# Expert loop of a mixture of experts: the next tile's layer 1 between a tile's two layers, and b2 in the rows of w2

### What is the reference?

```python
x = x + cross_attention(layernorm(x), ctx)            # unchanged
# feed-forward with self-attention, then:
hn2 = layernorm(x) * ln2_g + ln2_b                    # 4096 tokens x 256
logits = hn2 @ gate_w + gate_b                        # 8 experts
idx = argmax(logits)                                  # one expert per token
mid = relu(hn2 @ w1[e] + b1[e])                       # 256 -> 1024
y = mid @ w2[e] + b2[e]                               # 1024 -> 256
out = x + y[idx]
```

### What does the change do?

PE now does, in the step of tile n: layer 1 of tile n+1, the transpose of tile n+2, layer 2 of tile n. VectorE does mid of tile n, then the residual sum and the row numbers of n+2 (which wait for w2 of tile n), then the output of tile n-1. GpSimd issues w1 of n+2, rows of n+2, w2 of n+1, and the scatter of n-1. b2 is appended to the rows of w2, so its own gather is gone.

```diff
-        w2s = sb("w2s", [P, 2, FT, DM])
-        b2s = sb("b2s", [P, 2, DM])
+        w2s = sb("w2s", [P, 2, FT + 1, DM])
...
-            def tile(j, q, more):
-
-                dve.wait_ge(rows_in[q], reads(j, 16, 16))
-                dve.wait_ge(b2_in[q], reads(j, 16, 16))
-                freed(dve, ot_ready[q], j, 2)
-                v.tensor_tensor(resb[:, q, :], rows[:, q, DM:2 * DM], b2s[:, q, :], ALU.add)\
-                 .then_inc(resb_ready[q], 1)
+            def put_out(j, q):
+                dve.wait_ge(l2_full[q], reads(j, 1, 1))
+                freed(dve, scattered[q], j, 16)
+                v.tensor_scalar(sid[:, q, :], rec[:, bass.ds(2 * j + q, 1), 0], 0.0, None, ALU.add)\
+                 .then_inc(ot_ready[q], 1)
+                dve.wait_ge(resb_ready[q], reads(j, 1, 1))
+                v.tensor_tensor(ot[:, q, :], EO[q][:, 0:DM], resb[:, q, :], ALU.add).then_inc(ot_ready[q], 1)
+
+            def tile(j, q, n):
 
                 dve.wait_ge(l1_full[q], reads(j, 2, 2))
...
-                if more:
+                dve.wait_ge(rows_in[q], reads(j, 16, 16))
+                dve.wait_ge(w2_in[q], reads(j, 16, 16))
+                freed(dve, ot_ready[q], j, 2)
+                v.tensor_tensor(resb[:, q, :], rows[:, q, DM:2 * DM], w2s[:, q, FT, :], ALU.add)\
+                 .then_inc(resb_ready[q], 1)
+                if n is None or n + 2 < ETILES:
                     dve.wait_ge(w1_in[q], reads(j, 16, 16))
-                    dve.wait_ge(w2_in[q], reads(j, 16, 16))
                     v.tensor_scalar(gix[:, q, :], rec[:, bass.ds(2 * j + q + 2, 1), :].rearrange("p a c -> p (a c)"),
                                     0.0, None, ALU.add).then_inc(gix_ready[q], 2)
...
+                if n != 0:
+                    put_out(j - 1 + q, 1 - q)
...
-                if not last:
-                    turn(j + q, 1 - q)
+
+            def layer2(j, q):
                 pe.wait_ge(w2_in[q], reads(j, 16, 16))
                 pe.wait_ge(mid_act[q], reads(j, 1, 1))
+                pe.wait_ge(mid_dve[q], reads(j, 1, 1))
                 freed(pe, ot_ready[q], j, 2)
                 for f in range(FT):
-                    if f == FT // 2:
-                        pe.wait_ge(mid_dve[q], reads(j, 1, 1))
...
+            def tile(j, q, n):
+                if n is None or n + 1 < ETILES:
+                    layer1(j + q, 1 - q)
+                if n is None or n + 2 < ETILES:
+                    turn(j + 1, q)
+                layer2(j, q)
...
-            def tile(j, q, more):
-                if more:
-                    pool.wait_ge(turned[q], reads(j, 1, 1))
-                    pool.wait_ge(resb_ready[q], reads(j, 1, 1))
-                    fetch_rows(j + 1, q)
-
-                    pool.wait_ge(l1_full[q], reads(j, 2, 2))
-                    pool.wait_ge(mid_act[q], reads(j, 1, 1))
-                    pool.wait_ge(mid_dve[q], reads(j, 1, 1))
-                    fetch_w1(j + 1, q)
-                    pool.wait_ge(l2_full[q], reads(j, 1, 1))
-                    fetch_w2(j + 1, q)
-                pool.wait_ge(ot_ready[q], reads(j, 2, 2))
...
+            def tile(j, q, n):
+                if n is None or n + 2 < ETILES:
+                    pool.wait_ge(l1_full[q], reads(j, 2, 2))
+                    pool.wait_ge(mid_act[q], reads(j, 1, 1))
+                    pool.wait_ge(mid_dve[q], reads(j, 1, 1))
+                    pool.wait_ge(gix_ready[q], reads(j + 1, 2, 2))
+                    fetch_w1(j + 1, q)
                     pool.wait_ge(turned[q], reads(j, 1, 1))
                     pool.wait_ge(resb_ready[q], reads(j, 1, 1))
                     fetch_rows(j + 1, q)
+                if n is None or 0 < n < ETILES - 1:
+                    pool.wait_ge(l2_full[1 - q], reads(j - 1 + q, 1, 1))
+                    fetch_w2(j + q, 1 - q)
+                if n != 0:
+                    scatter(j - 1 + q, 1 - q)
```

More of the change, by code:

```diff
@@ L221 @@
 W1COLS = KT * FF + FT
+W2COLS = FT * DM + DM
 DCON = {}
@@ L236, in program @@
 def program(nc, x, ctxT, maskb, wqT, wk, wv, wo, cols, fwq, fwk, fwv, fwo, bo, gate_w, gate_b,
-            w1b, w2t, b2, ident_in, dcon_in, out):
+            w1b, w2b, ident_in, dcon_in, out):
     ctx = ExitStack()
@@ L402, in program @@
         gix_ready = pair("gix_ready")
-        rows_in, w1_in, w2_in, b2_in = pair("rows_in"), pair("w1_in"), pair("w2_in"), pair("b2_in")
+        rows_in, w1_in, w2_in = pair("rows_in"), pair("w1_in"), pair("w2_in")
         turned, turned_out = pair("turned"), pair("turned_out")
@@ L1463, in tiles @@
         def tiles(eng, step):
[L1465 to L1470, removed]
+            full = (ETILES - 3) // 2
+            for n in range(4):
+                step(n // 2, n % 2, n)
+            with eng.Fori(2, full) as j:
+                step(j, 0, None)
+                step(j, 1, None)
             for n in range(2 * full, ETILES):
-                step(n // 2, n % 2, n + 2 < ETILES)
+                step(n // 2, n % 2, n)
         block = ctx.enter_context(nc.Block())
@@ L1579, in tile @@
                 ins.then_inc(mid_dve[q], 1)
-                if more:
+                dve.wait_ge(rows_in[q], reads(j, 16, 16))
[4 more added lines that the diff above has]
+                if n is None or n + 2 < ETILES:
                     dve.wait_ge(w1_in[q], reads(j, 16, 16))
-                    dve.wait_ge(w2_in[q], reads(j, 16, 16))
                     v.tensor_scalar(gix[:, q, :], rec[:, bass.ds(2 * j + q + 2, 1), :].rearrange("p a c -> p (a c)"),
                                     0.0, None, ALU.add).then_inc(gix_ready[q], 2)
[L1586 to L1591, removed]
+                if n != 0:
+                    put_out(j - 1 + q, 1 - q)
             tiles(dve, tile)
+            put_out((ETILES - 1) // 2, (ETILES - 1) % 2)
         @block.tensor
@@ L1606, in turn, with layer1 @@
                 ins.then_inc(turned[q], 1)
-            def tile(j, q, more, last=False):
+            def layer1(j, q):
                 pe.wait_ge(turned_out[q], reads(j, 1, 1))
@@ L1636, in _ @@
             ins.then_inc(tokens_full, 1)
-            turn(0, 0)
-            tiles(pe, lambda j, q, more: tile(j, q, more, isinstance(j, int) and 2 * j + q == ETILES - 1))
+            for q in range(2):
+                turn(0, q)
+            layer1(0, 0)
+            tiles(pe, tile)
         @block.scalar
@@ L1655, in tile @@
                 ins.then_inc(mid_act[q], 1)
-                if more or not isinstance(j, int) or 2 * j + q + 1 < ETILES:
+                if n is None or 0 < n and n + 1 < ETILES:
                     turned_to(j + q, 1 - q)
-            turned_to(0, 0)
+            for q in range(2):
+                turned_to(0, q)
             tiles(act, tile)
@@ L1679, in fetch_w2, with scatter @@
             def fetch_w2(j, q):
-                gather(w2s[:, q, :, :].rearrange("p f d -> p (f d)"), w2t, gix[:, q, 1:2], w2_in[q], E * P - 1)
-                gather(b2s[:, q, :], b2, gix[:, q, 2:3], b2_in[q], E - 1)
+                gather(w2s[:, q, :, :].rearrange("p f d -> p (f d)"), w2b, gix[:, q, 1:2], w2_in[q], E * P - 1)
+            def scatter(j, q):
+                pool.wait_ge(ot_ready[q], reads(j, 2, 2))
+                freed(pool, scattered[1 - q], j + q, 16)
+                pool.sem_inc(p_gate, 1)
+                gp.indirect_dma_start(out, bass.IndirectOffsetOnAxis(sid[:, q, 0:1], 0), ot[:, q, :], None,
+                                      bounds_check=TOK - 1, oob_is_err=False).then_inc(scattered[q], 16)
             for q in range(2):
@@ L1694, in tile @@
                     fetch_rows(j + 1, q)
-                    pool.wait_ge(l1_full[q], reads(j, 2, 2))
-                    pool.wait_ge(mid_act[q], reads(j, 1, 1))
-                    pool.wait_ge(mid_dve[q], reads(j, 1, 1))
-                    fetch_w1(j + 1, q)
-                    pool.wait_ge(l2_full[q], reads(j, 1, 1))
-                    fetch_w2(j + 1, q)
-                pool.wait_ge(ot_ready[q], reads(j, 2, 2))
[L1704 to L1707, removed]
+                if n is None or 0 < n < ETILES - 1:
[3 more added lines that the diff above has]
+                    scatter(j - 1 + q, 1 - q)
             tiles(pool, tile)
+            scatter((ETILES - 1) // 2, (ETILES - 1) % 2)
             for q in range(2):
@@ L1729 @@
     w2 = np.asarray(L0_ffn_w2).reshape(E, FT, P, DM).transpose(0, 2, 1, 3).reshape(E * P, FT * DM)
+    b2 = np.repeat(np.asarray(L0_ffn_b2), P, axis=0)
     dcon = np.zeros((P, NDCON), np.float32)
@@ L1747 @@
         "gate_b": np.asarray(L0_ffn_gate_b).reshape(1, E),
-        "w1b": np.concatenate([w1, b1], axis=1), "w2t": w2, "b2": L0_ffn_b2,
+        "w1b": np.concatenate([w1, b1], axis=1), "w2b": np.concatenate([w2, b2], axis=1),
         "ident_in": np.eye(P, dtype=np.float32), "dcon_in": dcon,
```

### What does the profiler show before the change?

One profiled execution on the slowest core, in us unless ns is written; L12 is line 12 of the kernel. 1 busy time (PEld: TensorE's weight loads), 2 busy tenths in 40 slices (PEclk: granted clock), 3 DMA queues, 4 the chain that ended last, 5 costly groups with the idle time before them and its releaser, 6 DMA issues. The chain is left out here.

```text
span 1443.4 us, 27529 instructions
## 1 busy us (share of the span) xinstructions
PE 1296.1 (90%) x7138; PEld 922.7 (64%) x7138; DVE 942.6 (65%) x6185; ACT 854.2 (59%) x2061; POOL 682.9 (47%) x816
## 2 busy tenths in 40 slices
PE   7868799999999999999999999989828888888886
PEld 6445665666667567576566666655417778877775
DVE  4878979987997996997998899444162222222221
ACT  2335588788697787878878879778611222222221
POOL 3566373553555456346356355320133556655553
PEclk9989999999999999999999999999857999999998
DMA  5210651641842663374274174185132552554451
GB/s 183 86 54 37 155 97 41 166 90 37 180 97 63 129 133 78 85 158 83 73 157 93 35 179 92 42 202 90 44 108 85 179 172 66 195 194 154 154 178 23
DMA packets 104988, 161.15 MB, mean 112 GB/s; under 512 B 35058, under 2 KB 58232, under 8 KB 100760
## 3 DMA queue, kind: packets, MB, share of 16 engines
q1 hardware_dynamic: 86760, 106.51, 31.6%
q0 software_dynamic: 18096, 53.19, 11.6%
HBM read 161.81 MB, written 46.53 MB: 144 GB/s over the span
## 5 line engine op out<-in xcount | busy, mean ns | idle before, releaser
L1013 ACT ACTIVATE pt<-fr 128x512 f32<-128x512 f32 x512 | 277.0, 617 | 25.7 <-PE fr L613 22.5
L1244 DVE CUSTOM_DVE_ANT_0 over<-fr,over 128x256 f32<-128x256 f32 x512 | 198.0, 419 | 85.8 <-ACT over L1023 79.2
L1023 ACT ACTIVATE over<-fr 128x256 f32<-128x256 f32 x512 | 178.7, 391 | 52.9 <-PE fr L613 48.5
L613 PE MATMUL fr<-qs,ks 128*128 128x512 f32 x512 | 189.1, 452 | 3.7 <-DMA qs<-cT 1.3
L613 PE MATMUL fr<-ks,qs 128*128 128x256 f32 x512 | 170.0, 350 | 7.7 <-DVE nmax L1244 3.7
L1358 POOL TENSOR_TENSOR m<-m,e 128x1024 f32<-128x1024 f32 x32 | 75.9, 2370 | 184.9 <-DVE m L1180 184.9
L613 PEld LDWEIGHTS fr<-qs,ks 128*128 128x128 f32 x512 | 87.1, 188 | 86.5 <-issue 50.5
L613 PE MATMUL fr<-kd,qs 128*128 128x256 f32 x512 | 137.0, 282 | 0.0
L814 PE MATMUL ob<-pt,v 128*32 128x512 f32 x1024 | 136.4, 605 | 0.6 <-ACT pt L1013 0.5
L613 PEld LDWEIGHTS fr<-ks,qs 128*128 128x128 f32 x512 | 97.1, 190 | 43.6 <-DVE nmax L1244 25.0
L613 PE MATMUL xs<-VW,pT 128*128 128x256 f32 x512 | 120.0, 389 | 1.8 <-issue 1.7
(11 more groups left out here) (211 smaller groups left out, 2943.7 us busy)
## 6 DMA issues: line engine op xcount, KB each, us to landing
parts_d<-parts SPq DMA_DIRECT2D x32, 512.0 KB, 4.2
ks<-parts_d SPq DMA_DIRECT2D x128, 128.0 KB, 3.9
qs<-parts_d SPq DMA_DIRECT2D x128, 128.0 KB, 4.1
xy_d<-xy SPq DMA_DIRECT2D x32, 256.0 KB, 4.0
kd<-diff_d SPq DMA_DIRECT2D x128, 64.0 KB, 4.0
xyf<-xy_d SPq DMA_DIRECT2D x32, 256.0 KB, 4.2
rows_d<-row SPq DMA_DIRECT2D x32, 256.0 KB, 3.4
diff_d<-diff SPq DMA_DIRECT2D x16, 256.0 KB, 2.3
```

The source lines that it names most:

```text
L613: return pe.matmul(o, l, r, start=first, stop=last)
L1013: act.activation(pt[:, t % 2, h, :], fr_bank(b, "st", 16 * g + n)[:, :], ACT.Exp, scale=D ** -0.5)\
L1023: act.activation(over[:, (16 * g + n + 64 * b) % NREL, :], fr_bank(b, "fs", 16 * g + n)[:, S // 2:S], ACT.Relu)\
L1244: v.tensor_tensor_reduce(rest, fr_bank(b, "fs", 16 * g + n)[:, 0:S // 2], rest, 1.0, -BIG, ALU.add, ALU.max, nmax[:, g % 2, 4 * h + t:4 * ...
```

### What were the times without the change?

| | us |
|---|---|
| median of three runs | 1405.8 |
| lowest, highest | 1400.51, 1406.14 |
| profiled execution, span | 1443.4 |
| PE busy in it | 1296.1 (90%) |
| DVE busy | 942.6 (65%) |
| ACT busy | 854.2 (59%) |
| POOL busy | 682.9 (47%) |
| first layer 1 of the expert loop starts | 1094.95 |
| last layer 2 starts | 1428.36 |

### Did it help?

The kernel now needs 4.6% more time.

The changed kernel takes 1468.3 us (median of four runs, 1462.0 to 1472.7) against 1403.2 us (1399.3 to 1406.1) before: ratio 1.046, 95% interval 1.042 to 1.050, 65 us slower. The profiled execution of the changed kernel has a span of 1459.8 us.

What follows compares the result with a forecast made beforehand. The prediction took TensorE's tile loop as the bound, held up by mid before and by the gather chain after: 26 us saved at 8.0 us a tile, 35 us lost at expert changes, 9 us slower, about 1415 us (1380 to 1441, 8 in 10).

Steps and rivals of the forecast that it cites:

- The second half of layer 2 waits for VectorE's mid; 8.5 us a tile; 26 us saved.: Middle of the expert loop: TensorE's wait for mid makes about 8.5 us a tile; removing it gives 8.0, 26 us saved.
- the 45: Expert loop: the most the change can give, some 45 us, from removing the mid wait and one b2 gather per tile.
- The row numbers wait for mid, rows and w2 of tile n, and the rows gather stands behind w1.: Added loop through the gathers: row numbers of tile n+2 come late; rows land 7.2 to 9.8 us after layer 1.
- In quiet tiles the chain of 7.2 to 9.8 us makes 8.0 us a tile.: Gather chain against TensorE's turn after 7.25 us: two tiles take 14.5 to 17.1 us against 17.0; 8.0 a tile taken.
- this case: Strongest faster way: mid 0.2 us after layer 1, gathers stall 2 us per change; 1372 us; faster by over 0.5%: 0.30.
- 5 us at each of the seven changes, 35 us.: Changes of expert: w1 ahead of the rows and late w2 holding back row numbers cost 5 us each, 35 us.

### Why was the prediction wrong?

The main cause of the 65 us: the new order puts VectorE's wait for a tile's w2 in front of the work that fetches the rows and w1 of the tile after next. With that wait moved behind layer 2, the row numbers and w1's index in buffers of their own written ahead of it, and the rows gather ahead of w1's, the kernel took 1396.8 us instead of 1468.3; the order of the layers and the bytes moved were the same. Two other variants tell the wait from what was changed with it. With only the rows gather put ahead of w1's the kernel took 1465.4 us. With the whole order of the changed kernel, but no weights moved after the first two tiles, the row numbers still wait for mid but no w2 transfer holds them back, and it took 1407.8 us.

The forecast was 9 us slower (1415 us, 1380 to 1441), the sum of 26 us saved and 35 us lost. It was 65 us slower. The direction held, but the forecast itself had given it only 0.53. The loss by the gathers came in the way that was forecast but larger; the saving was not there. Of the 56 us missed, some 31 are the saving (26 us forecast, some 5 us lost with no weights moved) and some 25 the loss at the changes of expert (60.5 us against 35).

**"The second half of layer 2 waits for VectorE's mid; 8.5 us a tile; 26 us saved."** This step failed. It took its stalls from one trace with a span of 1443.4 us, while the timed runs of the same kernel took 1399 to 1406 us. A second trace, of 1404.7 us, has no wait for mid, and its loop takes 292.7 us instead of 337 (the forecast's 338). Without any gap 39 tiles are 282 us, so at most some 10 us were to be had, not 45; nor do the 45 follow from the forecast's own numbers, which leave 338 - 282 = 56. That the span and the timed runs differed by 40 us stood in the table; the prediction worked with both as if they were one. With VectorE's wait for w2 moved behind layer 2 the loop takes 285.4 us, 7 us less than before, and the kernel 1396.8 us. With b2 put into the rows of w2 and the old order of the layers kept, it took 1398.3 us. So nearly all of that prize is the b2 gather, and no gain of the new order is shown.

**"The row numbers wait for mid, rows and w2 of tile n, and the rows gather stands behind w1."** The chain is there: TensorE waited 56.2 us for rows. But its parts are not alike. With the rows gather put ahead of w1 the kernel still took 1465.4 us, so the place behind w1 cost nothing of note. With no weights to wait for, 60 of the 65 us were gone. The wait for w2 cost nearly all.

**"In quiet tiles the chain of 7.2 to 9.8 us makes 8.0 us a tile."** Too much. Far from a change of expert the changed kernel takes 7.4 us a tile, and with no weights moved after the first two tiles it took 1407.8 us, 0.35% above before. mid starts 0.2 us after layer 1, not 1.2 or 2.7 us; those numbers were the odd execution again. The forecast had named this case and priced it with 7.4 us a tile, but together with 2 us per change of expert, at 1372 us (1405.8 - (338 - 39 x 7.4) + 7 x 2 is 1370).

**"5 us at each of the seven changes, 35 us."** The mis-sized term: (1468.3 - 1407.8) / 7 = 8.6 us each, 60.5 us in all. The forecast named w2 as what holds back the row numbers, but its 5 us came without a working, and three things are not in them.

The first is how many gathers a change of expert moves. The buffers are double, so the trace has two w1 gathers (5.5 to 5.8 us each) and two w2 gathers (5.8 to 7.4 us each) that move weights at each of the seven changes, not one. At the change around 1180 us TensorE waited for rows 1.10, 1.91 and 3.87 us in three tiles running.

The second is how far the w2 deadline moved for VectorE. The w2 gather of tile n can start when layer 2 of tile n-2 has freed the buffer. Before, layer 1 of tile n ends 3.57 + 0.22 + 3.45 + 3.57 = 10.8 us after that. In the new order it ends 3.6 us after. TensorE's own need of w2 stays at about 11 us in both, so w2 is not late for TensorE; but VectorE comes to its wait after mid, some 7 us sooner, and everything behind it stands: 75.1 us in 22 waits, each ended by a w2 gather that lands. That feeds on itself, because GpSimd issues the next w2 gather behind w1's, which waits for the row numbers: the one issued at 1181.02 came 3.5 us after layer 2 had freed its buffer, against 1.7 us in the kernel with the late wait (at 1167.44). In the second trace of before, VectorE waits 29.9 us for b2 too, but while layer 1 still runs: TensorE never waits for mid, and for rows only 3.7 us after the first tile. The Trainium skill ("Perfetto Trace Analysis", Sequencer Loop) has an engine's instructions wait in their queue for semaphores, and "PSUM — Partial Sum Buffer", Engine vs sequencer instructions, calls VectorE's queue strictly first in, first out; the trace agrees: with only the rows' dependence on w2 taken away (1425.5 us), one wait of 7.87 us for w2 still delayed the index of w1 and the next row number, which stood behind it.

The third is the clock: around some of these waits TensorE's granted clock fell (0.69 in the 11 us from 1190 us, 1.00 before and after), and six layers 2 took 5.3 to 6.2 us instead of 3.6, 12.5 us in all. No layer 2 is slow in the second trace of before.

The balance of the two loops is 355.1 - 292.7 = 62.4 us. Waits for rows inside them give 50.7 - 3.7 = 47.0 us and the slow layers 2 12.5 us, together 59.5 us.

Could the transfers themselves have been the limit? A gather of w2 took 6.8 us from issue to landing between 1170 and 1200 us (median of three). The Trainium skill ("DMA: Bandwidth & Descriptors", Measured) has 6.15 us of transfer for 1 MB; the trace's number, which counts from the issue, is 0.65 us longer. The same transfers fit into a loop of 285.4 us once nothing waited for them too early, so they were not.

### What carries over to other kernels?

When two stages are swapped in a software pipeline, look beside the resource they compete for at every wait of the helper engines: an engine that works in order carries a wait for data which it needs late in front of work that others need soon. A wait belongs beside the first point where the data is due anyway, here the end of layer 2, and an index buffer shared by three gathers makes each wait for the slowest. Freeing one consumer is not enough: with only the rows taken out from behind the wait the kernel took 1425.5 us, with all of them 1396.8. And before a saving is read from a trace, its span is to be compared with the timed runs: 40 us of difference there was the whole supposed prize.

### What did the runs show of the hardware?

One execution of an unchanged program carried 93.3 us of VectorE waits, in 22 places, that the trace puts down to "remote" and that another execution did not have (spans 1443.4 and 1404.7 us). Its cause was not found. TensorE's idle time was in part paid for twice: six waits of 1.9 to 4.0 us were followed by a layer 2 of 5.3 to 6.2 us instead of 3.62, with the granted clock at 0.50 in the one looked at; two waits of 3.7 and 3.8 us were not. An indirect gather that moves nothing is not free: GpSimd spends 1.0 us on its issue and 0.3 us up to the next, and in the changed kernel such gathers of w1 took 2.1 to 2.2 us from issue to landing.
